# Hand-placed loads of ScalarE's table sets in a windowed-attention and convolution kernel

## The edit

The two one-element activations become explicit table loads (`preload_act_table`), and the scratch tile with its memset goes. A first explicit load, of the set with Exp, is put in ACT's setup right behind its two DMA issues. `load_exp` now acts only where a gelu stood in the same step; the steps that are left out had the set with Exp already. With loads placed by hand, the compiler puts none of its own.

```diff
-        table_load = sb("table_load", 1, 2)
@@ scalar engine
             act.dma_start(channel_pack[:], by_channel).then_inc(const_loaded, 16)
             act.dma_start(lane_pack[:], by_lane).then_inc(const_loaded, 16)
+            act.preload_act_table(ACT.Exp)
@@
             def load_gelu(t):
                 if has(t - 1):
-                    act.activation(table_load[:, 1:2], table_load[:, 0:1], ACT.Gelu_apprx_tanh)
+                    act.preload_act_table(ACT.Gelu_apprx_tanh)
 
             def load_exp(t):
-                if has(t + 1):
-                    act.activation(table_load[:, 1:2], table_load[:, 0:1], ACT.Exp)
+                if has(t + 1) and has(t - 1):
+                    act.preload_act_table(ACT.Exp)
@@ gpsimd
             pool.memset(minus_half[:], -0.5).then_inc(half_set, 1)
-            pool.memset(table_load[:], 0.0)
```

## The computation

```python
def block(x):                       # a Swin block: windows of 7x7, shift 3, 3 heads
    y = layer_norm(x); y = roll(y, (-3, -3)); y = windows(y)
    q, k, v = split(y @ qkv_w + qkv_b)
    p = softmax(q * scale @ k.T + bias + mask)          # needs exp
    x = x + roll(unwindows((p @ v) @ proj_w + proj_b), (3, 3))
    y = gelu(layer_norm(x) @ fc1_w + fc1_b)             # gelu, tanh form
    return x + y @ fc2_w + fc2_b

def conv(x):
    y = depthwise_3x3(relu(x)) + dw_bias
    y = y @ pw_kernel + pw_bias
    return batch_norm(y)

out = conv(block(x))
```

## The kernel as it stood

| | |
|---|---|
| measured, median of 3 | 768.14 us |
| the profiled execution's own time | 766.94 us |
| its span, slowest core (all cores 763.2 to 765.1) | 765.1 us |
| granted TensorE clock, by core | 0.975 to 0.982 |
| busy: PE, DVE, ACT, POOL | 678.1, 651.6, 554.3, 366.8 us |
| share of the span: PE, DVE, ACT, POOL | 89%, 85%, 72%, 48% |
| chain of waits: PE, ACT, issue, DVE, POOL | 31%, 26%, 18%, 15%, 7% |
| line L852 (`load_gelu`) in that chain | 4% |

### One profiled run, no edit

The page is one execution under the profiler, slowest core; times in us unless marked ns, Lnnn a source line. Parts: engine busy times, 40 slices in busy tenths (PEclk is TensorE's granted clock), DMA queues, the critical chain, the costliest instruction groups (busy, mean ns, idle before and its releaser), DMA issues.

```text
span 765.1 us, 29587 instructions; the slowest of 8 cores (763.2 to 765.1 us)
## 1 busy us (share of the span) xinstructions
PE 678.1 (89%) x10392; PEld 507.6 (66%) x10392; DVE 651.6 (85%) x1685; ACT 554.3 (72%) x1284; POOL 366.8 (48%) x332
## 2 busy tenths in 40 slices
PE   4779999999999989999999999999999999998794
PEld 2466667776766766676676667667766766676563
DVE  6667488898888889888889988888999999988986
ACT  1557878877777887777788777778877777787551
POOL 2744444554653455464445545544564554434410
PEclk9979999999999999999999999999999999999798
DMA  3101001011111101111110111111011111000001
GB/s 94 28 24 29 28 24 38 29 44 43 32 41 39 39 28 45 43 28 45 38 40 28 44 44 31 41 39 40 28 43 44 43 30 39 24 28 28 23 20 53
DMA packets 18346, 28.05 MB, mean 37 GB/s; under 512 B 5196, under 2 KB 11244, under 8 KB 18204
## 3 DMA queue, kind: packets, MB, share of 16 engines
q1 hardware_dynamic: 17916, 25.47, 11.7%
q10 hardware_dynamic: 288, 0.70, 0.3%
HBM read 10.52 MB, written 9.63 MB: 26 GB/s over the span
## 4 chain that ended last, share of the span: by engine, by line
PE 31%; ACT 26%; issue 18%; DVE 15%; POOL 7%; ACTq 1%; DMA 1%; DVEq 0%; SPq 0%; POOLq 0%
PE psum L498 8%; POOL rstd L1327 7%; PE psum L552 5%; DVE stats L1090 4%; PE psum L645 4%; ACT L852 4%; ACT probT L793 4%; ACT hT L784 4%; PE psum L490 3%; ACT x1n L763 2%; ACT qk L725 2%; ACT vw L742 2%; DVE x L1194 2%; DVE acc L1071 2%; PE psum L514 2%
## 5 line engine op out<-in xcount | busy, mean ns | idle before, releaser
L1071 DVE SCALAR_TENSOR_TENSOR acc<-ymap,channel_pack,acc 96x784 f32<-96x784 f32 (+3 forms) x331 | 276.7, 837 | 13.0 <-DVE acc L1071 0.5
L1327 POOL TENSOR_TENSOR rstd<-squares,minus_half 112x7 f32<-112x7 f32 x64 | 133.3, 2082 | 314.5 <-DVE squares L1114 314.5
L498 PE MATMUL psum<-hT,lane_pack 128*96 128x336 f32 (+1 forms) x384 | 141.9, 492 | 0.0
L490 PE MATMUL psum<-x1T_high,w_high 128*128 128x448 f32 (+1 forms) x192 | 77.0, 401 | 35.1 <-ACT hT L784 20.9
L784 ACT ACTIVATE hT<-psum,bfc 128x448 f32<-128x448 f32 (+1 forms) x192 | 104.2, 575 | 3.4 <-PE psum L492 3.2
L1318 POOL TENSOR_TENSOR prob<-prob,srec 128x392 f32<-128x392 f32 x96 | 81.6, 851 | 29.2 <-DVE srec L1044 25.4
L1308 POOL TENSOR_TENSOR prob<-prob,smax 128x392 f32<-128x392 f32 x96 | 84.5, 895 | 14.3 <-DVE smax L1028 11.6
L1194 DVE TENSOR_TENSOR x<-psum,x_in 112x384 f32<-112x384 f32 x64 | 32.4, 507 | 54.9 <-PE psum L645 53.9
L498 PEld LDWEIGHTS psum<-hT,lane_pack 128*96 128x96 f32 x384 | 56.0, 163 | 29.9 <-issue 14.6
L763 ACT ACTIVATE x1n<-x,rstd 112x96 f32<-112x96 f32 x128 | 37.5, 363 | 48.7 <-POOL rstd L1327 48.7
L490 PEld LDWEIGHTS psum<-x1T_high,w_high 128*128 128x128 f32 x192 | 36.4, 190 | 54.6 <-issue 51.1
(11 more groups left out here) (122 smaller groups left out, 1424.7 us busy)
## 6 DMA issues: line engine op xcount, KB each, us to landing
out<-o_tile SPq DMA_DIRECT2D x31, 294.0 KB, 2.8
x_in<-x SPq DMA_DIRECT2D x32, 275.6 KB
k<-qk SPq DMA_DIRECT2D x64, 49.0 KB, 1.9
ymap<-ymap SPq DMA_DIRECT2D x32, 85.5 KB, 2.1
x_in<-x SPq DMA_DIRECT2D x32, 10.5 KB
x_in<-x SPq DMA_DIRECT2D x32, 7.9 KB
channel_pack<-by_channel ACTq DMA_DIRECT2D x1, 440.5 KB, 3.1
lane_pack<-by_lane ACTq DMA_DIRECT2D x1, 245.5 KB, 4.7
```

The costliest lines, as they stand in the source:

```text
L490: pe.matmul(to, w1_high[:, rows], x1T_high[:, tokens], start=True, stop=False)
L498: return pe.matmul(y_tiles[:, first:first + n], w2[:, m, :], hT[:, m, first * PT_:(first + n) * PT_].rearrange("p (j x) -> p j x", j=n), s ...
L1071: last = dve.scalar_tensor_tensor(out=dst, in0=src, scalar=taps[:, i:i + 1], in1=dst, op0=ALU.mult, op1=ALU.add)
L1327: pool.tensor_tensor(b["rstd"][:], b["squares"][:], minus_half[0:PT_], ALU.pow)\
```

## Timing with the edit

New time over old: 0.9975, so close to no change.

The change makes the kernel faster by a quarter of a per cent: 766.09 us (median of 13 executions) against 767.57 us (median of 13), a ratio of 0.9975 with a 95% interval of 0.9967 to 0.9984. That is a gain of 1.2 to 2.5 us, about 1.9 us. The forecast was 765.0 us from 768.14 us, a gain of 3.1 us. In some executions the cores of one die showed a lower granted clock and took some per cent longer; medians and ratios here leave these out.

The account below looks back on a forecast made before the run. No engine alone was taken to bound a step, but a chain of waits through ACT, PE, DVE and GpSimd. From 768.14 us, 3.0 us for the gelu activations and at most a few tenths for the first load gave 765.0 us, range 761.5 to 768.3.

Parts of the forecast that it names:

- The one-element activation holds the gelu back by 0.11 us: Behind each gelu table load: removing it saves 3.4 us if every strip passes it on, 2.5 if three in four; 3.0 taken.
- TensorE was waiting for the gelu's results: TensorE's waits for the gelus, 19.2 us in 30 waits, 0.64 us each: results coming 0.11 us sooner would help it.
- A load by hand lasts as long as an automatic one: ScalarE's table loads: the 1283 ns of each load stay, so no gain or loss from placing them.
- both kernels load in the same places: Table loads before and after the change: same places, 31 loads of 1283 ns on the gelu's line before.
- way to the other side: Hand loads do more, or shifted ACT work meets the norm badly: 0.15 us per strip, about 773 us; chance of slower 0.06.
- The activation for Exp is worth nothing: Behind the Exp load: removing it gains nothing, since ACT still sat idle 0.79 us for TensorE behind it.
- The first load moves off the wait for the first norm: At the start: the 1.3 us load moves ahead of the wait for the first norm's scale; at most a few tenths.

## Looking back

### Why the prediction was right in its direction and wrong in its account

**The main cause of the measured gain was not in the forecast.** With the scratch tile and its 89 ns memset put back, unused, the change gained nothing: a ratio of 1.0000 (0.9989 to 1.0011), beside 0.9974 for the plain change on the same chip. With a memset alone put back it was 1.0006 (0.9996 to 1.0016), with the tile alone 0.9952 (0.9934 to 0.9970, four executions). So the removed GpSimd instruction is worth about 0.0026 x 768 = 2.0 us. What the traces show of it, with a step as the time from one strip's first gelu to the next strip's: with that instruction, GpSimd stalls in the tenth step between two subtractions of a softmax, and the step takes 22.65 to 22.69 us; without it that step takes 22.12 us, and a smaller stall appears in the fifth step (22.28 in place of 22.12 us). That is 0.38 us net. Another 0.26 us lies outside the cores' spans: the time exceeds the slowest core's span by 1.86 to 1.88 us, as a mean, in each kernel with the memset and by 1.60 to 1.62 us in each without. The rest is only partly located. In the kernel with tile and memset kept, core 2's TensorE had a mean granted clock of 0.92 in the 22 us behind the long step, where the plain change had 1.00:

```profile
280.00:302.00 22.00, 21.16 (x321) 16.03 (x321) 17.64 (x47) 15.62 (x36) 11.48 (x10) 0.92 0.14 38
```

The same stretch and core of the plain change (window and its length, busy time and count of PE, PEld, DVE, ACT and POOL, then the clock, the DMA share and GB/s):

```profile
280.00:302.00 22.00, 20.46 (x325) 15.28 (x324) 19.34 (x51) 16.90 (x39) 11.53 (x10) 1.00 0.13 38
```

The clock records have 3.4 us at the lower of its two levels, 1.2 in place of 2.4 GHz, just behind that stall, and the core's 11th step took 23.52 us in place of 22.12. This happened on 5 of the 56 profiled cores whose kernels have the memset and on none of the 32 without, and the slowest core sets the time. The only other such records between 100 and 700 us are three in the kernel before without its small activation for the gelu, each in the step behind a 17th step of 22.6 us in place of 22.3: all eight stand behind a lengthened step. But 1.4 us on 5 cores of 56 is little beside the mean over all cores and executions, which differs by 1.8 us, 764.2 us with tile and memset kept against 762.4 us for the plain change. So over 1 us of the 2.0 is not located, and what ties it to the memset stays open. In single profiles the first 80 us and long steps that differ from core to core hide it: the two kernels with a memset alone and with the tile alone have the same mean span, 763.2 us, in theirs.

**The one-element activation holds the gelu back by 0.11 us, and three or four steps in four pass that on.** True of the gelu's start, wrong as a price. This is the term that was mis-sized: the usual step, the median of 28, shrank by 0.031 us, not by 0.11. The forecast took the distance between two starts, but what TensorE waits for is an end. Started 0.108 us sooner, the first gelu ended 0.083 us sooner, the third copy of the probabilities 0.03 to 0.04 us sooner, and the copy is what TensorE's next work stands behind. Put back behind the load, a small activation cost 0.033 us a step; put ahead of it, 0.035 us, although there it did not shorten any duration. 31 x 0.031 makes 1.0 us, where the forecast counted 2.5 to 3.4 us. The Trainium skill, in "Perfetto Trace Analysis" (Optimizing Scalar/DVE Operations), gives a ScalarE operation about 93 ns of busy time for its data access on SBUF, and says that the profiled latency is about twice this, since the half with the write acknowledgement overlaps the next instruction. The trace agrees as to the 0.20 us that a small activation shows and the 0.11 us from its start to the next; the price for what follows is 0.033 us all the same, and the measurement decides.

**TensorE was waiting for the gelu's results, 19.2 us in 30 waits, so these waits would shrink.** They did not: 19.3 us in 29 waits on the slowest core, 19.7 to 19.8 in 30 on the others. TensorE's work just ahead of that wait is itself released by the first gelu's end, which came 0.083 us sooner, and the second gelu's end came only 0.053 us sooner (3.38 and 3.33 us behind the load's start, medians over the steps), so both sides of the wait moved and the wait stayed.

**A load by hand lasts as long as an automatic one, and both kernels load in the same places.** The first half held, 1283 ns for each. The Trainium skill, in "ScalarE: Activation LUTs" (What ACT_TABLE_LOAD costs), states 1283 ns for every set, which the trace agrees with; it adds a drain of about 1380 ns to each switch, and here the measurement decides otherwise: in a usual step the load starts 0.02 us behind the end of the operation ahead of it, and the next operation 0.01 us behind the load, in every kernel of this study. The second half missed: the compiler had left out the load ahead of the last strip's gelus, since no Exp stands before them, and by hand it is a 32nd load. Without it the first of these gelus began 0.67 us sooner after the copies, and the kernel's ratio was 0.9965 in place of 0.9974. The forecast read 31 loads from its rows, for a kernel of 32 strips, and did not ask about the missing one. Its way to the other side, a load by hand that does more than an automatic one, is ruled out: an automatic load directly ahead of the gelu gave the same durations and a usual step of 22.113 us.

**The activation for Exp is worth nothing.** Right: put back alone, it left the usual step at 22.113 us; the idle time behind it only fell from 1.00 to 0.80 us.

**The first load moves off the wait for the first norm, worth a few tenths at most.** Not contradicted: the first gelu of the first strip started after 57.15 us before and 56.92 us after, means over the cores whose own spread is more than that.

So the sum by these figures is: some 1.0 us from the small activations in the usual steps, 0.3 us from the 14th step, 0.7 us given back by the 32nd load, and about 2.0 us from the memset, together 2.6 us against 1.9 us measured; each ratio's interval reaches about 0.8 us to either side. Only the last term shows in measured times. The first three make 0.6 us, too little for a ratio; the mean span over all cores and executions fits them, 764.7 us before and 764.2 us with tile and memset kept. One kernel does not: the kernel before without its small activation for the gelu should have gained 1.3 us by them and took 1.0011 (1.0001 to 1.0021) of the time; its long 17th step and the three cores at the lower clock behind it are seen, the rest is open. That the forecast's 765.0 us came near 766.09 us is luck: one term three times too large stood in for one that it lacked.

### What to carry to other kernels

Price a small operation by the end of the operation that another engine waits for, not by the distance of starts: here 0.11 us of starts were 0.03 us of step. When the loads of table sets are placed by hand, count them against the automatic ones first: the compiler drops those whose set is still loaded, and a repeated one costs its 1.28 us less the slack, 0.67 us at the last strip here. And when a variant differs by as little as the 0.25% here, run the change with its incidental lines (a tile, a memset) kept: here one setup instruction of 89 ns was worth more than the rest of the change.

### What the runs showed of the hardware

**A stall at a fixed place of GpSimd's program.** Counting GpSimd's records in the trace from 0, the delayed subtraction is number 320 on all eight cores of the seven kernels with the memset, and number 192 on all eight cores of the four without it, though these are different strips, some 110 us apart; 320 - 192 = 128. The change has a semaphore instruction at number 320, and the kernel with tile and memset kept has one at number 192, and there no gap shows. Behind each of these late subtractions one or two instruction packets of 8 KB moved over queue 14, the first 0.62 to 1.05 us after its start. The same queue moved 55 packets in the whole span, so one packet near one stall says little; one behind each of 88 says more. The DMA view of the change, from 158.8 to 160.0 us of core 0 (number 192 started at 158.90):

```profile
DMA packets 1, 0.01 MB, mean 7 GB/s; under 512 B 0, under 2 KB 0, under 8 KB 0
...
q14 instruction: 1, 0.01, 1.7%
```

This fits a stall where one piece of the program ends and the next is taken up, hidden when a wait stands there anyway. ScalarE has a gap of the same kind in the 14th step of the kernel before, at its record 1339 on all eight cores, and in the 17th step of the kernel before without the small activation for the gelu, at record 1595 on all eight cores: 256 apart, twice 128. The reading as a change of pieces is argued and not shown: no run moved the stall by a count of its own choice. The Trainium skill, in "Advanced Engine Details and Errata" (ISA Cache), tells of an instruction cache of two lines with 256 instructions each; the distance of 128 records and the packets of 8 KB here are half of that, and the measurement decides for this queue.

**Longer durations without lost time.** With a small activation between load and gelus, the first gelu shows 0.61 us and the third copy of probT 0.51 us; without it 0.63 and 0.56 us, and the two gelus behind that copy 1.03 in place of 0.95 us. It ends where ScalarE next idles for 0.45 us: the two copies of attnT show 0.87 us in both. It does not come from the load by hand and not from the moment of the start, as an automatic load and a small copy ahead of the load gave the long durations too. What in ScalarE causes it stays open.
